# Per-row scales of a vision-transformer tower: steps on one column merged or moved from VectorE to GpSimd, new load queues, new orders

**Profiler page.** The page is one execution under the profiler, slowest core; times in us unless marked ns, Lnnn a source line. Parts: engine busy times, 40 slices in busy tenths (PEclk is TensorE's granted clock), DMA queues, the critical chain, the costliest instruction groups (busy, mean ns, idle before and its releaser), DMA issues.

```text
span 51.2 us, 1022 instructions
## 1 busy us (share of the span) xinstructions
PE 42.1 (82%) x295; PEld 33.8 (66%) x295; DVE 35.0 (68%) x153; ACT 28.5 (56%) x79; POOL 26.8 (52%) x49
## 2 busy tenths in 40 slices
PE   1999906799999999999999999969873998568600
PEld 1779807599889999999999996533222594357300
DVE  1083295334053066098989999999999999999910
ACT  0380000502041498278775769998889997989000
POOL 5888950044019028940735521839769999960000
PEclk9999999999999999999999999999999999999999
DMA  0499899999999710000000000000000000000352
GB/s 0 94 331 329 278 326 316 279 263 246 233 222 213 258 53 13 0 0 0 0 0 0 6 0 0 0 6 0 13 0 0 0 0 0 0 6 6 125 169 62
DMA packets 5730, 4.92 MB, mean 96 GB/s; under 512 B 1254, under 2 KB 4828, under 8 KB 5724
## 3 DMA queue, kind: packets, MB, share of 16 engines
q1 hardware_dynamic: 3740, 3.23, 24.7%
q10 hardware_dynamic: 1984, 1.63, 11.3%
HBM read 4.40 MB, written 0.45 MB: 95 GB/s over the span
## 4 chain that ended last, share of the span: by engine, by line
DVE 36%; DMA 20%; PE 19%; issue 10%; SPq 6%; POOL 3%; DVEq 0%
DMA patch_sb<-patches_dram 20%; PE psum L846 8%; PE psum L887 5%; DVE ymax L713 4%; DVE h_sb L606 3%; DVE y_sb L688 3%; DVE out_sb L762 2%; DVE xmax L659 2%; DVE xg_sb L653 2%; DVE nmax L592 2%; PE psum L908 2%; DVE st L612 2%; SPq L302 2%; DVE k L680 1%; POOL rinv L383 1%
## 5 line engine op out<-in xcount | busy, mean ns | idle before, releaser
L846 PE MATMUL psum<-wtok_sb,patch_sb 128*128 128x192 f32 (+2 forms) x60 | 11.4, 331 | 1.9 <-DMA wtok_sb<-w_tok_dram 1.6
L846 PEld LDWEIGHTS psum<-wtok_sb,patch_sb 128*128 128x128 f32 (+2 forms) x60 | 9.5, 182 | 2.8 <-issue 1.9
L369 POOL TENSOR_TENSOR rstd<-ve,expo 128x1 f32<-128x1 f32 (+2 forms) x5 | 2.9, 578 | 10.9 <-DVE ve L580 10.9
L447 ACT ACTIVATE h_sb<-psum 128x192 f32<-128x192 f32 (+2 forms) x5 | 1.6, 329 | 10.3 <-PE psum L858 10.3
L1021 PE MATMUL psum<-warm_sb 128*128 128x256 bf16 x37 | 5.8, 322 | 1.0 <-DVE warm_sb L791 1.0
L1021 PEld LDWEIGHTS psum<-warm_sb 128*128 128x128 bf16 x37 | 4.1, 116 | 2.2 <-DVE warm_sb L791 1.0
L570 DVE BATCH_NORM_STATS2 st<-h_sb 128x6 f32<-128x192 f32 (+2 forms) x5 | 1.8, 357 | 5.4 <-ACT h_sb L447 5.4
L391 POOL TENSOR_TENSOR yg_sb<-y_sb,gout_sb 128x512 f32<-128x512 f32 (+2 forms) x4 | 5.1, 1274 | 0.6 <-DVE y_sb L688 0.4
L383 POOL TENSOR_TENSOR rinv<-ve,expo 128x1 f32<-128x1 f32 (+2 forms) x5 | 3.4, 671 | 3.7 <-DVE ve L623 3.7
L887 PE MATMUL psum<-xT_sb,a_sb 96*96 96x128 f32 (+2 forms) x40 | 4.7, 264 | 0.0
L887 PEld LDWEIGHTS psum<-xT_sb,a_sb 96*96 96x96 f32 x40 | 4.4, 163 | 0.0
(11 more groups left out here) (123 smaller groups left out, 107.0 us busy)
## 6 DMA issues: line engine op xcount, KB each, us to landing
patch_sb<-patches_dram ACTq DMA_DIRECT2D x5, 192.0 KB, 5.9
wtok_sb<-w_tok_dram SPq DMA_DIRECT2D x2, 288.0 KB, 4.5
patch_sb<-patches_dram SPq DMA_DIRECT2D x3, 192.0 KB, 8.2
wout_f<-w_out_dram SPq DMA_DIRECT2D x1, 384.0 KB, 9.0
win_f<-w_in_dram SPq DMA_DIRECT2D x2, 128.0 KB, 8.3
gout_sb<-g_out_dram SPq DMA_DIRECT2D x1, 256.0 KB, 8.7
patch_sb<-patches_dram SPq DMA_DIRECT2D x1, 240.0 KB, 10.2
win_f<-w_in_dram ACTq DMA_DIRECT2D x1, 192.0 KB, 8.0
```

The source lines that it names most:

```text
L846: nc.tensor.matmul(in_embed[t][0:n, 0:D], lhsT, wtok_sb[:, k, :], start=(k == 0), stop=False)
```

**Old kernel.**

| | before |
|---|---|
| time, median of 3 runs | 53.68 us (53.52 to 55.32) |
| the profiled execution: time, span | 53.0 us, 51.2 us |
| granted TensorE clock | full in every slice |
| TensorE busy | 42.1 us (82%) |
| VectorE busy | 35.0 us (68%), 153 instructions |
| ScalarE busy | 28.5 us (56%) |
| GpSimd busy | 26.8 us (52%), 49 instructions |
| VectorE, 40 slices of 1.28 us, in tenths | `1083295334053066098989999999999999999910` |
| TensorE, likewise | `1999906799999999999999999969873998568600` |
| GpSimd, likewise | `5888950044019028940735521839769999960000` |
| chain that ended last | VectorE 36%, DMA 20%, TensorE 19%, issue 10% |

**Computes.**

```python
h = einsum('bnd,ed->bne', patches, W_tok) + b_tok            # 768 -> 192
h = concatenate([cls_tok, h], axis=1)                        # 37 tokens
x = layernorm(h)                                             # eps 1e-5
Q, K, V = split(x @ W_proj.T, 3)
h = h + (x + softmax(Q @ K.T + causal_mask) @ V)
z = layernorm(h)
def bitlinear(x, w, g):
    xn = x * rsqrt(mean(x * x) + 1e-6) * g
    s = 127 / max(max(abs(xn)), 1e-5)                        # per row
    q = clip(round(xn * s), -128, 127) / s
    ws = 1 / max(mean(abs(w)), 1e-5)                         # per matrix
    wq = clip(round(w * ws), -1, 1) / ws
    return q @ wq.T
up, gate = split(bitlinear(z, w_in, g_in), 2)                # 192 -> 2 x 512
h = h + bitlinear(silu(gate) * up, w_out, g_out)             # 512 -> 192
```

**Patch.** Four steps on one column leave VectorE for every tile. `ve2f` and `ms` become GpSimd's, inside `pow2` and `pow3`. `sp1` and `alpha`, and `sp2` and `al2f`, become one step each: instead of `max(xmax * rinv, 127) * wdeq` VectorE computes `max(xmax * (rinv * wdeq), wdeq)`, with the factors of 127 moved, and the products `rinv2w` and `rinv3w` are new steps of GpSimd (`r2w`, `r3w`). GpSimd so gains four steps a tile. The last sixth of the token weights is loaded by ScalarE's queue, behind the patches of tile 0, the rest of the second half by SyncE's queue; the three loads of the token rows go from SyncE's to GpSimd's queue. All five lists have a new order, and the PSUM banks are assigned anew (left out below, with the declarations of tiles and semaphores).

```diff
--- before.py
+++ after.py
@@ -78,21 +78,21 @@
 
 
         psum = [bank(f"psum{b}") for b in range(8)]
-        in_embed = [psum[b] for b in (1, 2, 3, 5, 0)]
+        in_embed = [psum[b] for b in (1, 2, 4, 6, 2)]
         in_a = [psum[b] for b in (0,)]
-        in_xT = [psum[b] for b in (4, 2, 3, 2, 4)]
-        in_gT = [psum[b] for b in (6, 3, 6, 4, 3)]
-        in_v = [psum[b] for b in (4, 1, 1, 1, 4)]
-        in_score = [psum[b] for b in (1, 5, 0, 5, 4)]
-        in_pT = [psum[b] for b in (5, 2, 2, 0, 0)]
-        in_pv = [psum[b] for b in (1, 6, 6, 6, 1)]
-        in_q1T = [psum[b] for b in (5, 2, 6, 5, 3)]
-        in_gate = [psum[b] for b in (3, 3, 4, 1, 5)]
-        in_up = [psum[b] for b in (5, 0, 2, 6, 0)]
-        in_q2T = [psum[b] for b in (4, 2, 3, 6, 0)]
-        in_q2U = {4: psum[4]}
-        in_out = [psum[b] for b in (1, 5, 2, 3, 1)]
-        in_wsum = [psum[b] for b in (6, 3)]
+        in_xT = [psum[b] for b in (3, 0, 6, 0, 2)]
+        in_gT = [psum[b] for b in (5, 5, 5, 5, 0)]
+        in_v = [psum[b] for b in (3, 4, 4, 1, 1)]
+        in_score = [psum[b] for b in (1, 0, 3, 6, 2)]
+        in_pT = [psum[b] for b in (2, 1, 1, 4, 3)]
+        in_pv = [psum[b] for b in (1, 6, 3, 5, 0)]
+        in_q1T = [psum[b] for b in (5, 4, 5, 2, 3)]
+        in_gate = [psum[b] for b in (6, 3, 1, 0, 2)]
+        in_up = [psum[b] for b in (2, 6, 4, 5, 6)]
+        in_q2T = [psum[b] for b in (1, 4, 3, 2, 6)]
+        in_q2U = {4: psum[1]}
+        in_out = [psum[b] for b in (0, 5, 4, 3, 0)]
+        in_wsum = [psum[b] for b in (3, 0)]
         in_warm = psum[7]
 
 
...
@@ -297,10 +297,7 @@
         def _(sp):
             sp.dma_start(wqk_sb[:, 0:2], w_qk[:, 0:2]).then_inc(s_wqk, 16)
             sp.dma_start(wtok_sb[:, 0:PART_CH], w_tok[:, 0:PART_CH]).then_inc(s_wtok[0], 16)
-            sp.wait_ge(token_zeroed, 1)
-            for r in range(0, KIND_ROWS, 32):
-                sp.dma_start(token_sb[r:r + 2], token_rows[r:r + 2]).then_inc(s_token, 16)
-            sp.dma_start(wtok_sb[:, PART_CH:KCH], w_tok[:, PART_CH:KCH]).then_inc(s_wtok[1], 16)
+            sp.dma_start(wtok_sb[:, PART_CH:KCH - 1], w_tok[:, PART_CH:KCH - 1]).then_inc(s_wtok[1], 16)
             sp.dma_start(patch_sb[:, 0:PART_CH, P * 1 - P:P * 1 - P + SIZE[1]],
                          patches[:, 1, 0:PART_CH, 0:SIZE[1]]).then_inc(s_patch[1], 16)
             sp.dma_start(patch_sb[:, 0:PART_CH, P * 2 - P:P * 2 - P + SIZE[2]],
@@ -328,8 +325,11 @@
 
         @block.gpsimd
         def _(pool):
+            nc.gpsimd.memset(expo[:], -0.5).then_inc(expo_ready, 1)
             nc.gpsimd.memset(token_sb[:], 0.0).then_inc(token_zeroed, 1)
-            nc.gpsimd.memset(expo[:], -0.5).then_inc(expo_ready, 1)
+            pool.wait_ge(token_zeroed, 1)
+            for r in range(0, KIND_ROWS, 32):
+                nc.gpsimd.dma_start(token_sb[r:r + 2], token_rows[r:r + 2]).then_inc(s_token, 16)
             nc.gpsimd.memset(pats[:], 0.0).then_inc(pats_zeroed, 1)
             pool.wait_ge(pats_zeroed, 1)
             for first, hidden, query in ((0, hidden_at, query_at), (32, hidden_late, query_late)):
@@ -379,6 +379,10 @@
             def pow2(t):
 
                 n = ROWS[t]
+                pool.wait_ge(mv2_ready, t + 1)
+                nc.gpsimd.tensor_scalar(ve2[0:n, t:t + 1], mv2[0:n, t, 1:2], (1.0 + EPS_RMS) * FLOOR ** 2,
+                                        EPS_LN * EPS_RMS * FLOOR ** 2,
+                                        ALU.mult, ALU.add).then_inc(ve2_ready, 1)
                 pool.wait_ge(ve2_ready, t + 1)
                 nc.gpsimd.tensor_tensor(rinv2[0:n, t:t + 1], ve2[0:n, t:t + 1], expo[0:n, :],
                                         ALU.pow).then_inc(rinv2_ready, 1)
@@ -394,6 +398,10 @@
             def pow3(t):
 
                 n = ROWS[t]
+                pool.wait_ge(eps3_ready, t + 1)
+                pool.wait_ge(ssq_ready, t + 1)
+                nc.gpsimd.tensor_scalar(ms3[0:n, t:t + 1], ssq[0:n, t:t + 1], FLOOR ** 2 / HID,
+                                        eps3[0:n, t:t + 1], ALU.mult, ALU.add).then_inc(ms3_ready, 1)
                 pool.wait_ge(ms3_ready, t + 1)
                 nc.gpsimd.tensor_tensor(rinv3[0:n, t:t + 1], ms3[0:n, t:t + 1], expo[0:n, :],
                                         ALU.pow).then_inc(rinv3_ready, 1)
@@ -405,6 +413,22 @@
                 nc.gpsimd.tensor_scalar(yr_sb[0:n, t, :], yg_sb[0:n, t, :], k2[0:n, t:t + 1], ROUND + LOW_BITS,
                                         ALU.mult, ALU.add).then_inc(yr_pool_ready, 1)
 
+            def r2w(t):
+                n = ROWS[t]
+                if t == 0:
+                    pool.wait_ge(wdeq_ready, 1)
+                pool.wait_ge(rinv2_ready, t + 1)
+                nc.gpsimd.tensor_scalar(rinv2w[0:n, t:t + 1], rinv2[0:n, t:t + 1], wdeq[0:n, 0:1], 1.0 / QMAX,
+                                        ALU.mult, ALU.mult).then_inc(rinv2w_ready, 1)
+
+            def r3w(t):
+                n = ROWS[t]
+                if t == 0:
+                    pool.wait_ge(wdeq_ready, 2)
+                pool.wait_ge(rinv3_ready, t + 1)
+                nc.gpsimd.tensor_scalar(rinv3w[0:n, t:t + 1], rinv3[0:n, t:t + 1], wdeq[0:n, 1:2], 1.0 / QMAX,
+                                        ALU.mult, ALU.mult).then_inc(rinv3w_ready, 1)
+
             def wround(c):
 
                 src, tmp = [(win_f, win_t), (wout_f, wout_t)][c]
@@ -412,15 +436,17 @@
                 nc.gpsimd.tensor_scalar(tmp[:], src[:], winv[:, c:c + 1], ROUND,
                                         ALU.mult, ALU.add).then_inc(wround_ready, 1)
 
-            pow1(0); hx(0); pow1(1); pow1(2); hx(1); pow1(3); hx(2); hx(3); wround(0); pow1(4); pow2(0)
-            wround(1); pow2(1); pow2(2); hx(4); pow2(3); yg(0); pow3(0); pow2(4); yg(1); yg(2); pow3(1); yg(3)
-            pow3(2); yrp(1); pow3(3); pow3(4); yrp(3)
+            pow1(0); pow1(1); hx(0); hx(1); pow1(2); pow1(3); pow2(0); wround(0); r2w(0); pow1(4); hx(2)
+            pow2(1); r2w(1); hx(3); hx(4); pow2(2); r2w(2); wround(1); pow2(3); r2w(3); yg(0); pow3(0); pow2(4)
+            r3w(0); r2w(4); yg(1); pow3(1); yg(2); yg(3); pow3(2); yrp(1); pow3(3); pow3(4); yrp(3); r3w(1)
+            r3w(2); r3w(3); r3w(4)
 
         @block.scalar
         def _(act):
             nc.scalar.dma_start(wqk_sb[:, 2:4], w_qk[:, 2:4]).then_inc(s_wqk, 16)
             nc.scalar.dma_start(patch0_sb[:, 0:PART_CH], patches[:, 0, 0:PART_CH]).then_inc(s_patch0[0], 16)
             nc.scalar.dma_start(patch0_sb[:, PART_CH:KCH], patches[:, 0, PART_CH:KCH]).then_inc(s_patch0[1], 16)
+            nc.scalar.dma_start(wtok_sb[:, KCH - 1:KCH], w_tok[:, KCH - 1:KCH]).then_inc(s_wtok[1], 16)
             act.wait_ge(expo_ready, 1)
             nc.scalar.activation(table_out[:, 0:1], expo[0:1, :], ACT.Exp)
             nc.scalar.dma_start(patch_sb[:, PART_CH:KCH, P * 1 - P:P * 1 - P + SIZE[1]],
@@ -554,11 +580,11 @@
                 nc.scalar.dma_start(out[FIRST[t] + EVEN[t]:FIRST[t] + ROWS[t], :],
                                     out_sb[EVEN[t]:ROWS[t], t, :]).then_inc(s_stored, 16)
 
-            hc(0); acopy(0); hc(1); hc(2); xTc(0); gTc(0); hc(3); wabs_(0); prb(0); xTc(1); xTc(2); pTc(0)
-            vc(0); xTc(3); hc(4); gTc(1); wabs_(1); gTc(2); prb(1); gTc(3); vc(1); pTc(1); xr(0); prb(2); xTc(4)
-            prb(3); vc(2); pTc(2); gTc(4); xr(1); pTc(3); q1c(0); prb(4); vc(3); tab(0); silu(0); pTc(4); vc(4)
-            q1c(1); xr(2); sq(0); q1c(2); xr(3); silu(1); q1c(3); silu(2); xr(4); sq(1); q1c(4); silu(3); sq(2)
-            silu(4); sq(3); yr(0); sq(4); yr(2); q2c(0); q2c(1); q2c(2); yrA(4); q2c(3); q2A(4)
+            hc(0); acopy(0); hc(1); xTc(0); gTc(0); prb(0); hc(2); xTc(1); pTc(0); vc(0); hc(3); gTc(1)
+            wabs_(0); vc(1); prb(1); xTc(2); hc(4); gTc(2); pTc(1); xr(0); xTc(3); wabs_(1); prb(2); xTc(4)
+            gTc(3); pTc(2); vc(2); gTc(4); prb(3); xr(1); q1c(0); prb(4); vc(3); pTc(3); tab(0); pTc(4); silu(0)
+            vc(4); q1c(1); xr(2); sq(0); q1c(2); xr(3); silu(1); q1c(3); silu(2); sq(1); xr(4); silu(3); q1c(4)
+            sq(2); sq(3); silu(4); yr(0); sq(4); q2c(0); yr(2); q2c(1); q2c(2); yrA(4); q2c(3); q2A(4)
             for t in ODD:
                 rest(t)
 
@@ -616,22 +642,13 @@
                 dve.wait_ge(st2_ready, t + 1)
                 nc.vector.bn_aggr(mv2[0:n, t, :], st2[0:n, t, :]).then_inc(mv2_ready, 1)
 
-            def ve2f(t):
-
-                n = ROWS[t]
-                dve.wait_ge(mv2_ready, t + 1)
-                nc.vector.tensor_scalar(ve2[0:n, t:t + 1], mv2[0:n, t, 1:2], (1.0 + EPS_RMS) * FLOOR ** 2,
-                                        EPS_LN * EPS_RMS * FLOOR ** 2,
-                                        ALU.mult, ALU.add).then_inc(ve2_ready, 1)
-
             def alpha(t):
 
                 n = ROWS[t]
-                dve.wait_ge(smax1_ready, t + 1)
-                if t == 0:
-                    dve.wait_ge(wdeq_ready, 1)
```

(101 more changed lines are left out.)

**Effect.** The kernel now needs 7.4% more time.

| | before | changed |
|---|---|---|
| time, median | 53.7 us | 57.66 us (57.43 to 58.91) |
| ratio, 95% interval | | 1.0743 (1.0695 to 1.0792) |
| the profiled execution: time, span | 53.0 us, 51.2 us | 57.72 us, 55.9 us |

The changed kernel is 7% slower. The forecast was 51.8 us.

What follows compares the result with a forecast made beforehand. VectorE was taken to set the end from the first attention output on. Of a possible gain of 2.2 + 0.5 us about 1.9 was counted, giving 51.8 us, between 50.2 and 53.8.

Steps and rivals of the forecast that it cites:

- The start: Token weights' second half, awaited 1.59 us by TensorE at 8.06, is issued earlier; at most 0.5 us gained.
- the case against the forecast: GpSimd's last pass 3.2 later less 2, last scales 1.1, late bias rows 0.5: 56.5 us; slower by over 2%: 0.13.
- VectorE's dense stretch: VectorE's nearly unbroken work from tile 0's residual (21.82) should begin one to three microseconds earlier.
- Twenty steps at 0.11 each: Four one-column steps a tile leave VectorE, nearly all behind 21.82: 2.2 us gained.
- a price of 1.1 to 3.2 us: About six new GpSimd operations between tile 4's power and the last rounding pass, at 0.19 to 0.54 each.
- an earlier start of 2: A start 2 us earlier covers GpSimd's low price of 1.1 with about 1 us to spare.

**Why the prediction was wrong.**

The change cost 4 us where 1.9 were forecast to be won. The main cause is the load of the bias rows over GpSimd's queue: with that alone put back, the kernel took 55.65 us instead of 57.7, and where the twenty steps had been put on VectorE already, putting the rows back too took it from 56.83 to 54.63 on one chip. What is left with both put back is second: 54.63 us is 1.7 us, 3.5%, over the kernel before on the same chip; it lies in the new orders, the merged formulas, the new PSUM banks or the split of the token weights. The twenty steps on GpSimd are third: put back, they gave 0.9 us alone, compared across chips, and 1.0 (55.65 to 54.63) on one chip with the bias rows put back as well. The three sum to 4.9 us over the 52.95 us of that chip; on the first chip the kernel before took 53.7, and the loss measured there is the smaller by that.

1. *The start was counted as a gain of at most 0.5 us, from the earlier token weights.* That gain is not shown: with the rows on their old queue and the split of the weights kept, the first tile's bias matmul started at 8.31, 9.40 and 9.42 in three traces, against 9.12 before. The rows on GpSimd's queue arrived at 8.71 instead of 6.03, VectorE's split of them takes 1.8 more, and the bias matmul of tile 0, behind which all tiles stand in TensorE's list, started at 10.60. The price was named only in the case against the forecast and put at 0.5; it was 2.0 to 2.2 us. This is the term that turned the sign at the start. TensorE works nearly without a gap from there to tile 4's attention, so a delay at the start goes through: tile 4's residual came at 37.20, and at 34.94 with the rows put back. The Trainium skill, "DMA: Bandwidth & Descriptors", section "Issuing engine by pattern", says that loads issued by SyncE or ScalarE are generally faster than those of GpSimd. The trace agrees: 7.15 us from the first issue to the arrival (1.56 to 8.71) against 4.41 (1.62 to 6.03).

2. *VectorE's dense stretch was to begin one to three microseconds earlier.* Its first step did: counted from the bias matmul, the residual of tile 0 came after 10.73 us instead of 12.70. But tile 1's came after 18.05 instead of 18.12. TensorE was not what held it: it ended tile 1's attention output 17.19 after the bias matmul, at 27.79, where it had taken 17.97. VectorE took that output only at 28.65. Ahead of the residual in its list stood the layernorm of tile 4, for whose root it now waited 0.68 for GpSimd, which had spent 0.96 on the first product of the weight scale just before. Timelines of TensorE and of VectorE in the changed kernel:

```profile
27.30 0.49 PE L921 MATMUL psum<-v_sb,pT_sb 114*114 114x192 f32 x2
```

```profile
27.62 0.64 DVE L612 TENSOR_SCALAR x_sb<-h_sb,mv,rstd 111x192 f32<-111x192 f32 x1 [0.68 <-POOL rstd L369]
```

An early first step of a stretch is no gain when the second step is not early.

3. *Twenty steps at 0.11 each were to take 2.2 us off the path.* In the changed kernel VectorE's busy time is 34.7 us, and 36.4 with the twenty steps put back on it: 1.7 for the twenty. But against the kernel before it fell by 0.3 only, and in the old orders, with the same steps given to GpSimd, not at all (35.0 us both times). One part of the gap is that the steps that stay cost more: a merged step delays the next one by 0.18 instead of 0.11, 0.7 us for ten, which the sum left out. Another part is the new order: with the steps back on VectorE, it was busy 23.5 us from tile 1's residual to the end, where the kernel before needed 21.4. The second pass of the rounding of the gate and up weights and three small steps stood ahead of that residual and stand behind it now. Timeline of that pass, before and in the changed kernel:

```profile
25.42 0.54 DVE L789 TENSOR_SCALAR win_q<-win_q 128x1536 bf16<-128x1536 bf16 x1
```

```profile
29.63 0.54 DVE L782 TENSOR_SCALAR win_q<-win_q 128x1536 bf16<-128x1536 bf16 x1
```

From the rows of the four steps (0.54, 0.21, 0.15 and 0.14) I estimate at most 1.0 us for this; no run moved them back. And once the twenty steps had left, VectorE was no longer the limit. What it waited for in the changed kernel from 34 us on:

```profile
DVE alpha L650 <- POOL rinv2w L421: 1.4, 2, 0.9
DVE k L726 <- POOL rinv L406: 0.9, 1, 0.9
```

Each of the long waits is for a value that GpSimd made on the way to a scale. With the twenty steps on VectorE there was no wait for GpSimd in this stretch.

4. *Against GpSimd's new steps stood a price of 1.1 to 3.2 us, covered by an earlier start of 2.* The price was right: the way from tile 4's power to the end of the last pass grew from 8.60 to 10.36, by 1.76. The cover did not exist: tile 4's power came at 40.02 instead of 37.07. The prediction had itself said that the earlier start would help the early tiles and not tile 4, and yet set it against a way that begins with tile 4. The same steps given to GpSimd in the old orders cost 6.2% (56.06 us), in the new orders 1.0 us; whether the new orders hide part of what the steps cost, or the places chosen for them on VectorE's list were poor, is not separated.

5. *The end.* TensorE waited 1.44 us for GpSimd's last pass, and from 50.4 us on its granted clock was 0.53, near the lower of its two levels (1.2 of 2.4 GHz). Busy times and clock of that stretch of the changed kernel (clock in the third column from the end):

```profile
50.40:54.00 3.60, 2.74 (x20) 2.36 (x20) 2.92 (x11) 1.03 (x3) 1.04 (x4) 0.53 0.25 80
```

The last eight matmuls of the down product of two tiles took 1.49 instead of 0.83. From tile 4's residual to the end it was 16.50, and 16.16 with the rows on the old queue, where TensorE waited the same 1.44 and the clock stayed full up to the last step. So the fall is worth about 0.3 us, an estimate from these two traces, and what made the clock fall is not shown.

What stays open: how much of the 3.5% lies in the orders and how much in the merged formulas, the banks and the placing of the steps that were put back. Moving most of the rounding of the down weights, and the last scales, to their old places left the end 0.18 later in the trace, so it does not seem to lie there. Also open is what the rows alone on GpSimd's queue cost in the old orders: the traced execution ended 0.90 later than the kernel before, the other three took 1.8 to 1.9 us longer than that one.

**What to carry to other kernels.**

Before a load is moved to another queue, find the first instruction that waits for its data and what stands behind that instruction in its list: 11 KB of bias rows set the start of everything here. A step that takes 0.11 us in a full list need not give 0.11 us back when it leaves: with twenty steps gone, VectorE's busy time in the old orders was the same 35.0 us. Taking small steps from a full engine pays only while the engine that gets them keeps off the path, and steps that lie in the chain of a value (a power, then a scale, then a pass) are on the path of whichever engine they run on. An order that finishes the first tile earlier is judged by when the second and the last tile reach the engine that is full.

**What the runs showed of the hardware.**

Issuing the three small loads took GpSimd 1.79 us, where SyncE's queue took 0.89 for the same three in the kernel before, so that all of GpSimd's later start-up work came later too (its small select at 4.68 instead of 2.49):

```profile
1.62 0.89 SPq L302 DMA_DIRECT2D token_sb<-token_rows_dram  x3
```

A small GpSimd step was far longer than usual beside a VectorE pass: the first product of the weight scale took 0.96 (26.12 to 27.08) while VectorE's pass over the gate and up weights ran from 26.00 to 26.95; the four later products took 0.27. In the two other traces of the new orders with these products on GpSimd, the first one took 0.96 beside the same pass too. Timeline of the pass:

```profile
26.00 0.95 DVE L777 TENSOR_SCALAR win_q<-win_t 128x1536 bf16<-128x1536 f32 x1
```

The Trainium skill, "SBUF — State Buffer", section "SBUF: two separate sides", says that a VectorE operation in a mode that uses two ports (or with two inputs in SBUF, against a GpSimd operation that reads SBUF) shares a pair of ports with GpSimd as an exclusive lock: whichever starts first holds the pair for its whole instruction, and the other is blocked. The trace agrees with that for this pair of steps, the VectorE pass having started first; in which mode it ran, no row shows.
